# Early-fusion block on one core: transposes moved to TensorE, blocks paced over two steps, the attention quotient by logarithm and exponential

## Chip, cores and metric

The kernel runs on one core of a Trainium2 chip. The metric is the device time of one execution in microseconds (us); the profiler's record of one execution gives the rows below. Engines are called as in the profile: PE is TensorE (PEld its weight loads), DVE VectorE, ACT ScalarE, POOL GpSimd, SP SyncE, which here only issues DMAs.

## What is computed

The reference takes 64 images (3x96x96) and 64 texts of 32 tokens, and does this (cut to its core):

```python
h = patch_tokens(x) @ proj_w.T            # 256 windows of 20x20x3, 192 channels, + cls, + positions
h = concat([h, txt], 1)                   # 289 tokens of 192 channels
u = layernorm(h)
k, v = mix(u, mix_k) @ Wk.T, mix(u, mix_v) @ Wv.T
r = sigmoid(mix(u, mix_r) @ Wr.T)         # mix: x*m + x_prev*(1-m)
h = h + (r * wkv(k, v, -exp(time_decay), time_first)) @ Wo.T   # a running quotient (e1*num + e2*v)/(e1*den + e2) along the tokens
u = layernorm(h)
# 16 experts, 4 per token, chosen in 4 of 8 groups; one shared expert
y = sum_e w_e * ((silu(u @ Wu_e + bu_e) * (u @ Wg_e + bg_e)) @ Wd_e + bd_e) + shared(u)
h = h + y
```

## The kernel before

Two images make a pair (578 tokens, 5 tiles of 128 rows, `NT`), and there are 32 pairs. The kernel is a software pipeline of steps, one pair a step, and each pair is in another stage in each step. The stages are called lanes: **P** patches, **F** front (expand the patches to tokens, first layernorm, k, r, v), **W** the running quotient, the projection and the second layernorm, **S** logits and the shared expert, **R**, **Q**, **T**, **U** routing, scatter of rows to the experts and tables, **B**, **C**, **Z** collecting the experts' results with their weights ("mix") and storing. The experts' work is lane **M**: 416 blocks of 256 rows, 52 blocks for each chunk of 4 pairs, 13 blocks a step. M begins 6 steps after its pairs, lane C 11 steps after, so the first steps have no blocks and the last have only blocks and mixes.

The order on each engine is written out by a table of numbers for each engine (`PE_PLAN`, `ACT_PLAN`, `DVE_PLAN`, `POOL_PLAN`, `SP_PLAN`): the key is a place in a step of 34 units, the text the pieces of work. Negative keys lie in the step before. `program` sorts the pieces of a step, and puts the 13 blocks in at equal distances, shifted for each engine by `M_AT`. Engines take their instructions strictly in this order and wait for each other by semaphores.

All matrix products with 16-bit inputs need the rows turned, with the channels on the partitions. Before, DMA does that. For each pair there are five turns of `x1_rows` into `turned1` (read by k, v, r) and five of `x_rows` into `turned2` (read by logits and the shared expert); for each block one turn from DRAM into `xb` (4 buffers, loaded 3 blocks ahead):

```python
sp.dma_start_transpose(dst[:, :, t * 128:(t + 1) * 128], src).then_inc(done, 16)
sp.dma_start_transpose(xb[m % XBUF][:, :, :], x_dram[bass.ds(row, BLK), :]).then_inc(xb_in[m % XBUF], 16)
```

A block is, on PE, `block_up(n)` (10 matmuls of 256 columns into `upgate`) and `block_down(n-2)`: for each half of the rows one 16-bit matmul with the bias and one 32-bit matmul with `dn`, 192 columns each, into one of two banks of `y_ps`. On ACT it is `block_silu(n)` and the copy `block_out(n-2)` from `y_ps` to `y_sb`; on DVE `block_gate(n)`, which writes `act_out`. PE's `block_up(n)` waits for the silu and the gate of block n-2.

Lane W in the kernel before, for each of 3 groups of channels: `relu`, `exps` (ACT; the last of its five exponentials is exp(-r)), `shares` (POOL), `div` (DVE: den by a scan, d1, d2, and d3 = (1 + exp(-r)) * (e1*den + e2)), `rec` (DVE: `reciprocal` of 128x289), `quot` (DVE: num by a scan, t1, t3, and the product with the reciprocal). The lanes P, F, W and S share 3 banks of PSUM (`lanes_ps`), taken in turn in PE's order, so each matmul group also waits for the engine that reads the bank's last content.

Of the kernel before, what the change touches and what calls it, by code (L numbers as in the profile page):

```python
# [180 lines left out]
def program(plan, step, m_at):  # L181
# [19 lines left out]
    for i in range(PER_STEP):  # L201
        late, place = divmod(m_at + i, PER_STEP)
        m = PER_STEP * (step - int(late) - M_LAG) + i
        if 0 <= m < NB * CHUNKS:
            out.append((UNITS * place / PER_STEP, 0, "M", "", m))
    return sorted(out)


STEPS = range(-2, LAST_STEP + 1)
# [1184 lines left out]
```

## Time and profile before

| | |
|---|---|
| time, median of 2 runs | 3035.41 us (3035.26 to 3035.56) |
| the profiled execution | 3029.07 us |
| its span | 3026.6 us, 2.5 us less than its time |
| mean granted TensorE clock | 0.882 |

The span runs from the first instruction to the last; what lies around it is the 2.5 us. The stages can be told by their windows: up to 140 us weights and constants are prepared and the first pairs enter; from 140 to 513 us the steps have no blocks; from 513 to 2445 us there are 24 steps with all or nearly all lanes; up to 2675 us the lanes of the last pairs run out; up to 2863 us there are blocks and mixes; the rest is mixes alone. PE is the busiest engine (80% of the span), DVE follows (65%).

### The profile page before, as it was taken

How to read it: one execution, taken by the hardware profiler on the slowest of the kernel's cores; microseconds unless marked ns; L12 is line 12 of the kernel's file. 1: busy time of each engine (PE TensorE's matmuls, PEld its weight loads, DVE VectorE, ACT ScalarE, POOL GpSimd, SP SyncE). 2: the span in 40 equal slices, each digit the busy share in tenths (PEclk: the TensorE clock that was granted, in tenths of full speed). 3: DMA queues.
4: the chain of work that ended last, by engine and by line, in shares of the span. 5: the costliest groups of instructions: out<-in, count | busy, mean ns of one | idle time of the engine just before them, and what ended most of it. 6: DMA issues, size and time to landing. Idle time of an engine off the chain costs nothing. (4 is left out here: it accounts for less than half of the span.)

```text
span 3026.6 us, 53073 instructions
## 1 busy us (share of the span) xinstructions
PE 2407.3 (80%) x15480; PEld 1756.2 (58%) x15480; DVE 1957.2 (65%) x5154; ACT 1087.3 (36%) x2427; POOL 1547.8 (51%) x1553
## 2 busy tenths in 40 slices
PE   0677666999999999989898999899898978869800
PEld 0555555676766666666666666666666655546500
DVE  3367586767576868677785868686868776513322
ACT  1223333443444443434443444344343444223300
POOL 0011534333327574747475566657474747575555
PEclk9878778998999998989999899999999988779955
DMA  6211334565646685758676686658575866789932
GB/s 138 44 39 47 93 89 110 125 133 123 163 104 167 151 210 135 177 128 207 148 173 150 167 194 152 165 130 210 133 172 131 207 133 154 175 207 213 203 86 83
DMA packets 721499, 436.50 MB, mean 144 GB/s; under 512 B 502230, under 2 KB 694652, under 8 KB 715345
## 3 DMA queue, kind: packets, MB, share of 16 engines
q1 hardware_dynamic: 663889, 319.37, 46.8%
q0 software_dynamic: 57344, 113.75, 14.2%
q8 instruction: 146, 2.39, 0.3%
q14 instruction: 120, 0.98, 0.1%
HBM read 150.87 MB, written 193.90 MB: 114 GB/s over the span
## 5 line engine op out<-in xcount | busy, mean ns | idle before, releaser
L616 POOL DMA_INDIRECT expert_rows<-x_rows,slot_no x640 | 661.4, 1033 | 300.0 <-issue 184.4
L633 POOL DMA_INDIRECT taken<-expert_out,y_no x640 | 650.4, 1016 | 319.4 <-issue 179.4
L1311 PE MATMUL y_ps<-dn,act_out 128*128 x1664 | 529.7, 402 | 0.0
L1190 PE MATMUL lanes_ps<-patch,early_buf 120*93 120x192 f32 (+1 forms) x1920 | 340.3, 339 | 120.3 <-DMA early_buf<-in_pixels 98.5
L1190 PEld LDWEIGHTS lanes_ps<-patch,early_buf 120*93 120x93 f32 (+1 forms) x1920 | 319.8, 168 | 136.1 <-issue 100.0
L1143 DVE SCALAR_TENSOR_TENSOR acc<-taken,weight,acc 128x192 f32<-128x192 f32 (+1 forms) x640 | 223.3, 414 | 230.5 <-DMA taken<-expert_out,y_no 224.8
L752 ACT ACTIVATE y_sb<-y_ps 128x384 f32<-128x384 f32 x416 | 203.8, 490 | 393.4 <-PE y_ps L1311 273.8
L1222 PE MATMUL lanes_ps<-turned,kvr_Ah 128*128 128x289 f16 (+3 forms) x1536 | 304.0, 299 | 42.8 <-DMA turned<-x_rows 30.7
L1154 DVE SCALAR_TENSOR_TENSOR act_out<-upgate,bias_b,silu 128x256 f32<-128x256 f32 x416 | 193.1, 470 | 201.6 <-ACT silu L744 199.9
L1311 PEld LDWEIGHTS y_ps<-dn,act_out 128*128 128x128 f32 x1664 | 266.0, 201 | 85.3 <-issue 17.3
L744 ACT ACTIVATE silu<-upgate,bias_b 128x256 f32<-128x256 f32 x416 | 196.2, 472 | 294.6 <-PE upgate L1190 285.6
L591 POOL TENSOR_TENSOR rstd<-veps,half 128x5 f32<-128x5 f32 x64 | 78.8, 1231 | 423.5 <-DVE veps L894 422.6
L600 POOL TENSOR_TENSOR ev<-scan_buf,v 128x289 f32<-128x289 f32 x96 | 73.5, 765 | 428.4 <-ACT scan_buf L694 225.2
L1190 PE MATMUL upgate<-xb,up_Ah 128*128 128x256 f16 x832 | 176.3, 297 | 109.7 <-DVE act_out L1154 62.7
L1309 PE MATMUL y_ps<-bias,which 64*128 64x192 f16 x832 | 219.1, 263 | 0.0
L1222 PE MATMUL lanes_ps<-turned,kvr_Al 128*128 128x289 f16 (+3 forms) x768 | 213.7, 295 | 0.0
L1222 PE MATMUL lanes_ps<-turned,kvr_Bh 128*128 128x289 f16 (+3 forms) x768 | 213.3, 295 | 0.0
L1222 PE MATMUL lanes_ps<-turned,kvr_Bl 128*128 128x289 f16 (+3 forms) x768 | 213.2, 294 | 0.0
L1222 PEld LDWEIGHTS lanes_ps<-turned,kvr_Ah 128*128 128x128 f16 (+1 forms) x1536 | 145.0, 106 | 105.2 <-issue 59.0
L981 DVE TENSOR_TENSOR hs<-lanes_ps,hs 128x384 f32<-128x384 f32 (+1 forms) x96 | 47.0, 490 | 245.8 <-PE lanes_ps L1259 244.7
L1309 PEld LDWEIGHTS y_ps<-bias,which 64*128 64x128 f16 x832 | 77.8, 93 | 204.6 <-issue 202.3
L931 DVE RECIPROCAL mrun<-mrun 128x289 f32<-128x289 f32 x96 | 187.4, 1952 | 0.7
(225 smaller groups left out, 4966.4 us busy)
## 6 DMA issues: line engine op xcount, KB each, us to landing
expert_out<-y_sb SPq DMA_DIRECT2D x416, 192.0 KB
early_buf<-in_pixels SPq DMA_DIRECT2D x32, 1303.1 KB, 9.2
expert_rows<-expert_rows SPq DMA_DIRECT2D x128, 192.0 KB
token_sums<-hs SPq DMA_DIRECT2D x32, 480.0 KB, 3.4
acc<-token_sums SPq DMA_DIRECT2D x32, 480.0 KB, 4.3
out<-acc SPq DMA_DIRECT2D x32, 384.0 KB
expert_rows<-x_rows,slot_no POOLq DMA_INDIRECT x640
taken<-expert_out,y_no POOLq DMA_INDIRECT x640
```

What stands on the lines that cost most here:

```text
L591: pool.tensor_tensor(rstd[k][:, :], veps[k][:, :], half[:, :], ALU.pow).then_inc((pool_f, pool_w)[k], 1)
L616: pool.indirect_dma_start(out=x_dram[:, :], in_=x_rows[pair % XRING][0:rows, t, :], in_offset=None, out_offset=bass.IndirectOffsetOnAxis(a ...
L633: pool.indirect_dma_start(out=taken[j % TBUF][0:rows, t, :], out_offset=None, in_=y_dram[n // CP % Y_REGIONS][:, :], in_offset=bass.Indire ...
L744: act.activation(silu[m % 2][:, :], upgate[:, m % 2, 0, :], ACT.Silu, bias=bias_b[c % 2][:, 0, b:b + 1])\
L752: act.activation(y_sb[m % YBUF][:, :, :].rearrange("p k d -> p (k d)"), y_ps[:, m % 2, 0:2 * D], ACT.Copy)\
L931: dve.reciprocal(mrun[:, g, 1:SEQ + 1], mrun[:, g, 1:SEQ + 1]).then_inc(dve_w, 1)
L1143: dve.scalar_tensor_tensor(out=acc[0:rows, t, :], in0=taken[j % TBUF][0:rows, t, :], scalar=pick_of(weight, n, t, j)[0:rows], in1=acc[0:ro ...
L1154: dve.scalar_tensor_tensor(out=act_out[m % ABUF][:, :], in0=upgate[:, m % 2, 1, :], scalar=bias_b[c % 2][:, 1, b:b + 1], in1=silu[m % 2][: ...
L1190: mm = pe.matmul(dst, lhsT, rhs, start=(i == 0), stop=(i == len(terms) - 1))
L1222: mm = pe.matmul(out_ps[ps, k:SEQ], kvr_w[w][:, k, q, ws], turned1[:, i, cs], start=(k == 0 and m == 0), stop=(k == 1 and m == 4), skip_gr ...
L1309: pe.matmul(dst, which[c % 2][:, b:b + 1].to_broadcast([64, 128]), bias16[:, 2 * HID:2 * HID + D], start=(k == 0), stop=False, skip_group_ ...
L1311: mm = pe.matmul(dst, act_out[m % ABUF][:, k * 128:(k + 1) * 128], dn[:, e, :], start=False, stop=True, skip_group_check=True)
```

## The change

**Turns.** PE turns the rows by `transpose` (matmuls with the identity `id16`) into PSUM, and ACT copies them to SBUF. A pair has 15 such matmuls of 128 columns for `turned1` and 15 for `turned2`, in three pieces each (`turn1_0` to `turn2_2`), which take banks of `lanes_ps`. Blocks are loaded by a plain DMA into `xr` (3 buffers), turned by `block_turn` (6 matmuls into `xt_ps`) one block ahead, and copied into `xb` (2 buffers) by ACT's `block_x`. For `xt_ps`, `y_ps` shrinks from two banks to one, so `block_down(m)` waits for the copy of block m-1. The two bias matmuls of `block_down` become one with 384 columns.

**Quotient.** d3, the exponential of -r and the reciprocals are gone. ACT's `inv` takes Ln and then Exp (scale -1) of all three groups at once (128x867). DVE's new `outs` multiplies by it, and then by r, which ACT's copy from PSUM now makes by `Sigmoid`.

**Pace.** 26 blocks are placed over two steps at unequal distances (`M_TIMES`), and all five tables of order are new.

```diff
-XLEAD, XBUF, YBUF, ABUF = 3, 4, 3, 3
+XLEAD, XBUF, XT, YBUF, ABUF = 3, 3, 2, 3, 3
-M_AT = {"PE": 1.95, "ACT": 1.82, "DVE": 1.75, "SP": 2.9, "POOL": 0.3}
+M_TIMES = [9.3, 11.56, 12.26, 13.64, 16.25, 18.43, 21.5, 23.37, 24.83, 29.39, 34.05, 36.85, 38.08, 43.68, 44.47, 45.96, 47.54, 52.36, 55, 56.97, 58.57, 64.38, 67.53, 70.76, 71.89, 75.5]
+M_AT = {"SP": 9.94, "POOL": 0.78, "ACT": 6.37, "DVE": 9.67, "PE": 8.26}
...
+    start = (step - M_LAG) * UNITS
+    for k in range(-2, 2):
+        for i, t in enumerate(M_TIMES):
+            m = ((step - M_LAG) // 2 + k) * len(M_TIMES) + i
+            place = (m // len(M_TIMES)) * 2 * UNITS + t + m_at - start
...
-                    act.activation(kvr[q][:, g, :], bank(name)[:, 0:SEQ], ACT.Copy).then_inc(act_f, 1)
+                    act.activation(kvr[q][:, g, :], bank(name)[:, 0:SEQ], ACT.Sigmoid if q == "r" else ACT.Copy).then_inc(act_f, 1)
...
-                    act.activation(kvr["r"][:, g, :], kvr["r"][:, g, :], ACT.Exp, scale=-1.0).then_inc(act_w, 1)
...
+                    act.activation(dst[:, :, ts[0] * 128:ts[0] * 128 + w],
+                                   bank(f"turn{k}_{g}").bitcast(F16)[:, 0:3 * w].rearrange("p (c t) -> p c t", c=3), ACT.Copy).then_inc(mine, 1)
+                if name[:3] == "inv":
+                    dd = mrun[:, :, 1:SEQ + 1]
+                    act.wait_ge(dve_w, at(DVE["W"], "d22", n))
+                    act.activation(dd, dd, ACT.Ln).then_inc(act_w, 1)
+                    act.wait_ge(act_w, at(ACTE["W"], "ln", n))
+                    act.activation(dd, dd, ACT.Exp, scale=-1.0).then_inc(act_w, 1)
...
+            def block_x(m):
+                act.wait_ge(x_turned, m + 1)
+                if m >= XT:
+
+                    act.wait_ge(gate_ready, m - XT + 1)
+                act.activation(xb[m % XT][:, :, :], xt_ps[:, 0:3 * BLK].rearrange("p (c t) -> p c t", c=3), ACT.Copy).then_inc(x_copied, 1)
...
+                        if n == 0:
+                            block_x(0)
                         block_silu(n)
+                        if n + 1 < last:
+                            block_x(n + 1)
                         if n >= 2:
                             block_out(n - 2)
...
-                    dve.reciprocal(mrun[:, g, 1:SEQ + 1], mrun[:, g, 1:SEQ + 1]).then_inc(dve_w, 1)
...
+                if name == "outs":
+                    dve.wait_ge(act_w, at(ACTE["W"], "inv", n))
...
+                pe.wait_ge(x_copied, m + 1)
...
-                if m >= 2:
-
-                    pe.wait_ge(y_moved, m - 1)
+                if m >= 1:
+
+                    pe.wait_ge(y_moved, m)
...
                         experts[n] = block_up(n)
+                        if n + 1 < last:
+                            block_turn(n + 1)
                         if n >= 2:
                             block_down(n - 2, experts.pop(n - 2))
```

Three places of the order. The first is PE in the middle of the run, the end of a block and what follows it. `upgate` is the block's up and gate product, `y_ps` its down product, `xt_ps` the next block's turned rows. Before:

```order
L1190 MATMUL upgate<-xb,gt_Bl 128x256
L1309 MATMUL y_ps<-bias,which 128x192 [waits gated,y_moved]
L1311 ISA
L1311 MATMUL y_ps<-dn,act_out 128x192
L1309 MATMUL y_ps<-bias,which 128x192
L1311 MATMUL y_ps<-dn,act_out 128x192
```

After:

```order
L1206 MATMUL upgate<-xb,gt_Bl 128x256
L1338 MATMUL xt_ps<-id,xr 128x128 [waits x_copied,xb_in0]
L1338 MATMUL xt_ps<-id,xr 128x128 x5
L1348 MATMUL y_ps<-bias,which 128x384 [waits gated,y_moved]
L1353 ISA
L1353 MATMUL y_ps<-dn,act_out 128x192 x2
```

Six turns have come in, and one of the two bias matmuls is merged into the other, so that the two products with `dn` follow each other.

The second is ACT, where a pair's k is copied from PSUM (`k<-lanes_ps`). Before:

```order
L752 ACTIVATE y_sb<-y_ps 128x384 [waits y_out2,down_done]
L676 ACTIVATE k<-lanes_ps 128x289 [waits dve_wkv,pe_front]
L734 ACTIVATE bias_b<-route_ps 128x104 [waits gated,pe_table]
L676 ACTIVATE k<-lanes_ps 128x289 [waits dve_wkv,pe_front]
L744 ACTIVATE silu<-upgate,bias_b 128x256 [waits gated,gate_ready]
L752 ACTIVATE y_sb<-y_ps 128x384 [waits y_out0,down_done]
```

After:

```order
L727 ACTIVATE s_silu<-lanes_ps,par 128x289 [waits dve_shared,pe_shared]
L701 ACT_TABLE_LOAD
L701 ACTIVATE mrun<-mrun 128x3x289 [waits dve_wkv]
L703 ACT_TABLE_LOAD
L703 ACTIVATE mrun<-mrun 128x3x289 [waits act_wkv]
L669 ACTIVATE k<-lanes_ps 128x289 [waits dve_wkv,pe_front] x3
L669 ACT_TABLE_LOAD [waits dve_wkv]
L669 ACTIVATE r<-lanes_ps 128x289 [waits pe_front]
L669 ACTIVATE r<-lanes_ps 128x289 [waits dve_wkv,pe_front]
L752 ACT_TABLE_LOAD [waits gated]
L752 ACTIVATE silu<-upgate,bias_b 128x256 [waits gate_ready]
L760 ACTIVATE xb<-xt_ps 128x768 [waits gate_ready,x_turned]
```

`inv` (L701, L703) stands ahead of the copies, Ln and Exp and Sigmoid and Silu each have a function table loaded ahead of them, and the copy of the next block's rows (L760) follows the silu. In the whole program ACT's order has 274 table loads, before 116.

The third is DVE around the first layernorm of a pair (`hs<-lanes_ps,base` adds the expanded patches, `stats` and `mv` are its statistics) and the quotient of the pair before it (`drun`, `mrun`). Before:

```order
L931 RECIPROCAL mrun<-mrun 128x289 [waits dve_wkv]
L1154 SCALAR_TENSOR_TENSOR act_out<-upgate,bias_b,silu 128x256 [waits down_done,gate_ready,silu_done]
L880 TENSOR_TENSOR hs<-lanes_ps,base 128x384 [waits txt_in,pe_front]
L884 BN_STATS stats<-hs 128x6 [waits dve_front]
L884 BN_STATS stats<-hs 128x6
L935 SCALAR_TENSOR_TENSOR drun<-scan_buf,ev 128x289 [waits pool_wkv]
L938 TENSOR_TENSOR ev<-scan_buf,drun 128x289 [waits dve_wkv]
L940 TENSOR_TENSOR ev<-ev,k 128x289 [waits dve_wkv]
L943 TENSOR_TENSOR ev<-ev,mrun 128x289 [waits dve_wkv]
```

After:

```order
L899 TENSOR_TENSOR hs<-lanes_ps,base 128x384 [waits txt_in,pe_front]
L903 BN_STATS stats<-hs 128x6 [waits dve_front]
L903 BN_STATS stats<-hs 128x6
L899 TENSOR_TENSOR hs<-lanes_ps,base 66x192 [waits txt_in,pe_front]
L903 BN_STATS stats<-hs 66x6 [waits dve_front]
L909 COPY settled<-settled 1x1 [waits dve_front]
L911 BN_AGGR mv<-stats 128x2 x4
L911 BN_AGGR mv<-stats 66x2
L913 TENSOR_SCALAR veps<-mv 128x5 [waits dve_front]
L936 SCALAR_TENSOR_TENSOR drun<-scan_buf 128x289 [waits act_wkv]
```

The three parts of the layernorm's input now come together, ahead of the quotient, and no reciprocal stands between them.

## Rows read from the trace of the kernel before

**Rows 1.** The page, parts 1 and 2: busy time; granted clock in 40 slices.

```profile
PE 2407.3 (80%) x15480; PEld 1756.2 (58%) x15480; DVE 1957.2 (65%) x5154; ACT 1087.3 (36%) x2427; POOL 1547.8 (51%) x1553
PEclk9878778998999998989999899999999988779955
```

**Rows 2.** Windows: length, busy us of PE, PEld, DVE, ACT, POOL, clock, DMA, GB/s.

```profile
140.00:513.00 373.00, 257.98 (x1597) 196.93 (x1598) 266.95 (x677) 115.73 (x284) 125.25 (x129) 0.81 0.29 71
...
1388.00:1715.00 327.00, 292.41 (x1935) 214.15 (x1934) 238.92 (x639) 136.21 (x304) 195.87 (x193) 0.94 0.70 163
...
2445.00:2675.00 230.00, 182.33 (x1073) 121.49 (x1072) 142.53 (x405) 74.62 (x160) 142.27 (x143) 0.83 0.66 159
2675.00:2863.00 188.00, 164.69 (x951) 108.35 (x951) 61.05 (x158) 57.27 (x120) 106.42 (x111) 0.89 0.94 210
2863.00:3026.00 163.00, 5.47 (x29) 3.19 (x27) 36.05 (x104) 2.44 (x5) 96.08 (x100) 0.52 0.32 91
```

**Rows 3.** Waits of PE from 1390 to 1715 us: total, times, longest.

```profile
PE upgate L1190 <- DVE act_out L1154: 11.6, 5, 5.5
...
PE lanes_ps L1211 <- ACT v L676: 9.9, 4, 3.5
...
PE lanes_ps L1233 <- DVE y_lo L863: 7.2, 4, 2.5
```

**Rows 4.** Timeline among blocks alone: start, us, engine, what.

```profile
2755.91 0.38 PE L1190 MATMUL upgate<-xb,up_Ah 128*128 128x256 f16 x2
...
2757.10 0.25 PE L1309 MATMUL y_ps<-bias,which 64*128 64x192 f16 x1
...
2757.21 0.47 ACT L744 ACTIVATE silu<-upgate,bias_b 128x256 f32<-128x256 f32 x1 [0.60 <-PE upgate L1190]
2757.28 0.59 PE L1311 MATMUL y_ps<-dn,act_out 128*128 x2
...
2757.81 0.25 PE L1309 MATMUL y_ps<-bias,which 64*128 64x192 f16 x1
...
2757.99 0.59 PE L1311 MATMUL y_ps<-dn,act_out 128*128 x2
...
2758.42 0.38 PE L1190 MATMUL upgate<-xb,up_Ah 128*128 128x256 f16 x2
```

**Rows 5.** Timeline of PE in the projection, 32-bit products of 192 columns.

```profile
1505.41 0.49 PE L1233 MATMUL lanes_ps<-wo_B,o_B 128*128 128x192 f32 x2
1505.73 0.49 PE L1233 MATMUL lanes_ps<-wo_A,ev 128*128 128x192 f32 x2
```

**Rows 6.** Timeline of PE in the logits, 16 columns each.

```profile
1549.49 0.17 PE L1243 MATMUL lanes_ps<-gw_Bh,turned 128*128 128x16 f16 x1
1549.52 0.17 PE L1243 MATMUL lanes_ps<-gw_Bl,turned 128*128 128x16 f16 x1
```

**Rows 7.** Groups of ACT: count, busy us, mean ns, idle before.

```profile
L752 ACT ACTIVATE y_sb<-y_ps 128x384 f32<-128x384 f32 x416 | 203.8, 490 | 393.4 <-PE y_ps L1311 273.8 <-DMA expert_out<-y_sb 118.8 <-issue 0.8
...
L694 ACT ACT_TABLE_LOAD x56 | 71.8, 1283 | 1.0
...
L708 ACT ACTIVATE x_rows<-xn 128x640 f16<-128x640 f32 x64 | 47.0, 734 | 90.5 <-DVE xn L901 79.1 <-DMA expert_rows<-x_rows,slot_no 11.2
...
L695 ACT ACTIVATE r<-r 128x289 f32<-128x289 f32 x96 | 41.2, 429 | 0.0
...
L709 ACT ACTIVATE x_rows<-xn 128x320 f16<-128x320 f32 x64 | 29.1, 455 | 0.0
```

**Rows 8.** Groups of DVE, columns as in rows 7.

```profile
L931 DVE RECIPROCAL mrun<-mrun 128x289 f32<-128x289 f32 x96 | 187.4, 1952 | 0.7
...
L926 DVE SCALAR_TENSOR_TENSOR mrun<-r,mrun 128x289 f32<-128x289 f32 x96 | 45.7, 476 | 3.3
...
L943 DVE TENSOR_TENSOR ev<-ev,mrun 128x289 f32<-128x289 f32 x64 | 38.3, 598 | 2.2
```

**Rows 9.** DMA queues: packets, MB, share of 16 engines.

```profile
q1 hardware_dynamic: 663889, 319.37, 46.8%
```

More of the change, by code:

```diff
@@ L113 @@
-POOL_PLAN = {-5.16: "Q.scatter1", 1.39: "W.shares0 W.shares1 W.shares2 C.take1", 7.05: "F.rstd1", 9: "W.rstd2 C.take2 C.take3",
-            37.62: "B.take0", 42.61: "R.scatter0"}
-SP_PLAN = {-1.5: "S.turn2", 3.12: "U.tails0", 6.46: "Z.store", 8.16: "U.tails1", 12.37: "U.tails2 C.load", 19.34: "F.turn1",
-            21.24: "U.tails3", 24.12: "P.txt S.store", 33.45: "P.pixels", 38.46: "T.spread"}
+PE_PLAN = {-11.243: "S.turn2_0", -8.601: "S.turn2_1 S.turn2_2", -5.422: "S.logits0", -4.301: "S.logits1", -0.969: "F.expand0",
[3 rows of a table added]
+            31.919: "F.v2", 38.027: "T.which", 49.525: "T.bias"}
@@ L119, in choose_names @@
 def choose_names(c):
     return [c + s for s in ("thr", "gt", "eq", "cnt", "need", "cum", "le", "and", "sel")]
-PARTS = {"route1": ["lmax", "lsh", "lsum", "lrec", "score", "biased", "gsum"],
+PARTS = {"inv": ["ln", "inv"], "outs": [f"u{g}" for g in range(3)] + [f"o{i}" for i in range(4)], "route1": ["lmax", "lsh", "lsum", "lrec", "score", "biased", "gsum"],
          "route2": ["gsum_set"] + [f"gtop{t}" for t in range(RT)] + choose_names("g") + ["gbig", "masked", "masked2"],
@@ L168 @@
 READER.update({f"expand{i}": ("dve", f"h1_{i}") for i in range(3)})
+READER.update({f"turn{k}_{g}": ("act", f"turned{k}_{g}") for k in (1, 2) for g in range(3)})
 READER.update({f"{q}{g}": ("act", f"{q}{g}") for q in "kvr" for g in range(3)})
@@ L200, in program @@
                 out.append((st_, k, lane, name, step_ // CP - 1))
[L201 to L205, printed above, removed]
+    start = (step - M_LAG) * UNITS
[3 more added lines that the diff above has]
+            place = (m // len(M_TIMES)) * 2 * UNITS + t + m_at - start
+            if 0 <= place < UNITS and 0 <= m < NB * CHUNKS:
+                out.append((place, 0, "M", "", m))
     return sorted(out)
-STEPS = range(-2, LAST_STEP + 1)
+STEPS = range(-4, LAST_STEP + 3)
 def at(order, name, n):
@@ L305, in build_fusion @@
         bias_b = [sb(f"bias_b{p}", [128, 2, NB]) for p in range(2)]
-        xb = [sb(f"xb{i}", [128, 3, BLK], F16) for i in range(XBUF)]
+        xr = [sb(f"xr{i}", [128, BLK // 128, XROW], F16) for i in range(XBUF)]
+        xb = [sb(f"xb{i}", [128, 3, BLK], F16) for i in range(XT)]
         silu = [sb(f"silu{i}", [128, BLK]) for i in range(2)]
@@ L361, in build_fusion @@
         down_done, y_moved = sem("down_done"), sem("y_moved")
+        x_turned, x_copied = sem("x_turned"), sem("x_copied")
         def rows3(ap):
@@ L1224, in step @@
                     mm.then_inc(pe_f, 1)
+                if name[:4] == "turn":
+                    k, g = int(name[4]), int(name[6])
+                    ts = TILE_GROUPS[g]
+                    w = 128 * len(ts)
+                    rows, mine = ((x1_rows, pe_f), (x_rows[n % XRING], pe_s))[k - 1]
+                    if k == 1:
+                        pe.wait_ge(dve_f, at(DVE["F"], "X1_lB", n))
+                    else:
+                        pe.wait_ge(dve_w, at(DVE["W"], "X2_lB", n))
+                    for j, t in enumerate(ts):
+                        for c in range(3):
+                            mm = pe.transpose(out_ps.bitcast(F16)[:, c * w + j * 128:c * w + (j + 1) * 128],
+                                              rows[:, t, c * 128:(c + 1) * 128], id16[:, :])
+                    mm.then_inc(mine, 1)
                 if name[:4] == "proj":
@@ L1289, in block_up @@
                 e = expert_of(m)
-                x5 = [xb[m % XBUF][:, i, :] for i in (0, 1, 0, 2, 2)]
-                pe.wait_ge(xb_in[m % XBUF], 16 * (m // XBUF + 1))
+                x5 = [xb[m % XT][:, i, :] for i in (0, 1, 0, 2, 2)]
+                pe.wait_ge(x_copied, m + 1)
                 if m >= 2:
```

106 lines of the change are left out of this document (53 added, 53 removed), and 14 rows, old and new, of tables (ACT_PLAN, DVE_PLAN, PE_PLAN).

## The prediction

> **What bounds the kernel.** I read the busy times and the clock over the span first, then a table of windows by stage, then PE's waits in a steady stretch, then single blocks. PE is the busiest engine at 80% [rows 1], but that is a mean over stages. PE's 15480 matmuls are 484 a pair, so the 1935 of the window from 1388 to 1715 us are four steps of 81.8 us [rows 1, 2]. There PE is busy 292.4 of 327 us, which is 73.1 of 81.8 us a step, DVE 59.7, POOL 49.0, ACT 34.1 [rows 2]. So 24 of the steps (513 to 2445 us, 80.5 us each) are limited by what PE has to do and by 8.7 us a step in which it waits. The clock was 0.94 there: 12% of the stretch, some 10 us a step, at 1.2 instead of 2.4 GHz. Had PE worked in all of it, half of that, 5 us, would be lost; so PE's work at full clock is about 73.1 - 5 = 68 us a step, and 13.7 us of each step is waiting or slow clock. The reader is to see this in the other windows too: without blocks PE is at 69% and DVE at 72%, so these steps (62 us each) are bounded by chains between in-order engines. From 2675 to 2863 us there are 951 matmuls, which at 16 a block are 59 blocks of 3.2 us, with DMA at 0.94 of its time. At the end POOL's gathers and their mixes alone set the time [rows 2].
>
> **PE in a block.** From one up product to the next it is 2.51 us (2755.91 to 2758.42). Of that, bias to `dn` is 0.18, `dn` to the next bias 0.53, again 0.18, and 0.43 to the next up: 1.32 us [rows 4]. After, there is one bias matmul with 192 more columns. An up product is 256 columns, and ten of them take 1.07 us (the 1.19 us to the bias less a gap of about 0.1), so 192 columns are 0.08 us. Two products of that kind in sequence start 0.32 us apart [rows 5]. The new down part is 0.18 + 0.08 + 0.32 + 0.43 = 1.01 us, 0.31 less. The six turns of 128 columns are, by the same 0.107 us for 256 columns, 0.053 us each, 0.32 us, and the start of one more group that waits costs 0.1 to 0.2 us. Net +0.16 us a block, +2.1 us a step of 13 blocks. No transpose is in this trace. From below the nearest row is the spacing of 0.03 us of 16-column matmuls [rows 6], which gives 0.15 us a block less; from above each would stand alone with its 0.17 us of latency on top [rows 6], +1.0 us a block. I take 0.053, since weight loads hide even behind 16 columns in that row.
>
> **PE in the lanes.** 30 turns a step at 0.053 us are 1.6 us, and six group starts at 0.15 us are 0.9: +2.5 us. With the blocks that is +4.6 us a step, 72.6 us of work at full clock.
>
> The Trainium skill (TensorE: Matmul & The Clock Gate, Part 4: PE-mode transpose) says that a 128x128 transpose was about 275 ns in a kernel, and that transposes do not count as work for the clock gate. If its 275 ns were the spacing, 108 turns a step would be 30 us, which is an estimate from that page, and no row here shows it; the 16-column row has 170 ns of duration at a spacing of 30 ns, so I read the page's figure as a duration.
>
> **What PE no longer waits for.** Three kinds of wait make 28.7 of the 34.6 us in four steps [rows 3]. Expand waits 2.5 us a step for ACT's copy of v (L1211 on L676), which before stands behind exponentials on ACT; after, v0 and v1 follow a block directly and a block stands between expand0 and expand1, so I take that as gone. The projection waits 1.8 us a step (its row names y_lo, which is last in DVE's order behind the quotients); after, it waits for `outs`, which waits for `inv`. PE has k, r, one or two blocks and down0 between gate1 and the projection, about 12 us; ACT's `inv` takes about 4.5 us (two table loads at 1.28 [rows 7] and two passes over 867 columns at about 0.93, by the slope of 0.87 ns a column between the 640 and 320 column copies [rows 7]) and `outs` about 4, but in each second step the routing stands ahead of `outs` on DVE. I keep 1 us. The wait of the up product for the gate (L1154) is 2.9 us a step; DVE loses 5.5 us of work a step: three reciprocals of 1.95 and three d3 of 0.48 go, three products of 0.60 come [rows 8]. I keep 1.5 us. The waiting of 8.7 us becomes 8.7 - 2.5 - 0.8 - 1.4 = 4.0, plus 0.5 for new waits on ACT (below), and the slow clock, which follows waits, shrinks with it from 5 to 2.5. A step becomes 72.6 + 4.5 + 2.5 = 79.6 us, against 81.8 in that window: -2 us, over 24 steps **-48 us**.
>
> **ACT gets the work.** Per step: 13 copies of 768 columns at 0.734 + 128 x 0.00087 = 0.845 us [rows 7] are 11.0 us; the pair's turned rows 2 x (0.845 + 0.845 + 0.49) = 4.4; `inv` 1.9; 158 more table loads over 32 pairs, 4.9 at 1.28 us, 6.3; three exponentials of 0.43 go, -1.3 [rows 7]. So 34.1 becomes 56.4 of 79.6 us. That is no bound by itself, but PE's `block_up(n+1)` now needs ACT's copy, which stands behind `block_silu(n)`. In blocks alone this just fits: the silu starts 1.30 us after its up product, at 2757.21, takes 0.47, the copy 0.85, so it is over 2.62 us after the up product's start, plus a handover of about 0.05, against a PE slot of 2.51 + 0.16 = 2.67 [rows 4].
>
> The Trainium skill (ScalarE: Activation LUTs, What ACT_TABLE_LOAD costs) puts each switch at 2.66 us, since a drain of 1.38 us comes with the 1.28 us load. The row has 56 loads with 1.0 us of idle time ahead of all of them [rows 7], so I count no drain; by the page the added loads would be an estimated 13 us of ACT a step, and 63 of 80 us busy would still not be a bound by itself. It also says (Table sets: the hidden batching unit) that Ln and Exp share a set; the order has a load for each.
>
> **The steps without blocks** (six, 140 to 513 us): DVE is the busiest with 267 of 373 us [rows 2] and loses 5.5 us a step, and k no longer waits for five DMA turns in a row, but for turns on PE and three copies (2.2 us). I take 5 us a step, between 0 and 9: **-30 us**. In the run-out (2445 to 2675 us) the same for two steps: **-10**.
>
> **Blocks and mixes** (2675 to 2863 us): 59 blocks of 2.67 instead of 2.51 us cost +10; DMA, busy 0.94 of this stretch [rows 2], loses all 736 turns, which are a part of the 46.8% of the hardware queue [rows 9], so loads should no longer be late; of the 40 us above 59 x 2.51 I take back 17: **-7**. The blocks of a chunk end 13 units later in the last step (PE: 75.5 + 8.26 - 68 = 15.8 units against 2.5), so about five blocks that PE had to finish ahead of the last five pairs' mixes now run beside them: 5 x 2.7, **-14**. The mixes alone stay as they are.
>
> Sum: 3029.07 - 48 - 30 - 10 - 7 - 14 = 2920 us. The median before lies 6 us above its profiled execution, so the timed median should be **2926 us**, 3.6% less.
>
> **Rivals.** (1) PE's new work eats the gain: waits and clock stay between the old 13.7 us a step and 9. Then a step gains 0 or loses 4.6 us: 2926 + 48 = 2974 to 2926 + 48 + 110 = 3084 us. For it: in an in-order pipeline a removed wait often shows the next one behind it, and the routing on DVE now stands ahead of patch and projection. Against: expand's wait has a named cause that the order removes. 0.20. (2) **Slower:** ACT paces PE. Its place is where ACT has `inv`, k, r and v beside blocks: the copy for the next block stands behind a table load, a silu and what precedes them. About five such places a step, each late by a table load and a copy's rest, 1.5 us, cost 7.5 us a step, +180 us: 3106 us. It decides when what ACT has between two block copies lasts longer than what PE has between the two blocks: at `inv`, k, r that is about 11 us on ACT against 9 to 12 on PE. 0.11. (3) The turns cost PE twice, because it is granted 1.2 GHz during and after them: 3456 x 0.053 = +183 us, 3109 us. Slow stretches in this trace go with waits, not with short matmuls (clock 0.94 where PE is at 89%, 0.81 where it is at 69% [rows 2]). It is the page's rule on the clock gate, read as a mechanism of this kernel. 0.06. (4) More: the order closes nearly all waits, 2 us and 1 us of slow clock left, a step of 75.6: -4 x 24, about 2830 us. 0.18. My forecast, 2850 to 2974 us, has 0.45.
>
> **Numbers.** About 2% is what a measurement of this kernel can tell from no change, 2975 to 3096 us here. Faster: 0.45 + 0.18 = 0.63. Same: rival 1, 0.20. Slower: 0.11 + 0.06 = 0.17. The range of 2800 to 3060 us takes in rival 4 and most of rival 1, and leaves out the slower ones; the likeliest case alone is 2850 to 2974.
>
> **What would show it.** In the middle of the profile after, a step of 79 to 80 us with PE at 92% or more and a clock of 0.96 or more; turns 0.05 us apart; a block slot among blocks alone of 2.7 us; ACT near 70% busy; no wait of expand for v. If the up product waits for ACT's copy (`xb`), it is rival 2. If the clock falls inside blocks without a wait ahead, it is rival 3. I would be wrong above all if new waits of DVE (routing ahead of the patches) or of ACT take the place of the old ones one for one, or if the steps without blocks shrink by more than their DVE work.

## The result

The changed kernel takes 2787.16 us (median of 2 runs, 2781.86 to 2792.46) against 3035.41: ratio 0.918 [0.911, 0.926]. The forecast was 2926 us with a range from 2800 to 3060, so the sign was right, the gain of 248 us more than twice the 109 expected, and the time lies 13 us below the range.

Parts 1 and 2 of the page after, which answer to [rows 1]:

```profile
PE 2334.1 (84%) x18520; PEld 1899.6 (68%) x18520; DVE 1806.1 (65%) x5058; ACT 1726.7 (62%) x3161; POOL 1524.4 (55%) x1553
PEclk9988787899999999999999999999999999989975
```

PE executes 3040 more matmuls and is busy for 73 us less. The digits of the clock say why: from the ninth slice on the granted clock is 9 nearly everywhere, so the same products take less time. The windows after (columns as in [rows 2]; the second and third stand for the 24 steps, and 1313 to 1603 us is four of them):

```profile
130.00:501.00 371.00, 255.30 (x1800) 204.48 (x1797) 246.18 (x689) 170.05 (x338) 116.88 (x121) 0.81 0.21 56
501.00:1022.00 521.00, 488.22 (x3953) 402.86 (x3954) 362.67 (x1005) 370.35 (x675) 235.54 (x238) 0.97 0.45 133
1313.00:1603.00 290.00, 281.97 (x2319) 233.23 (x2320) 221.66 (x629) 218.54 (x399) 191.79 (x193) 1.00 0.57 171
2445.00:2677.00 232.00, 195.27 (x1454) 146.38 (x1455) 69.98 (x181) 116.17 (x209) 142.66 (x149) 0.91 0.71 209
```

A step is 290 / 4 = 72.5 us, of which PE is busy for 281.97 / 4 = 70.5 at a clock of 1.00. Against [rows 2] the span of 236 us less divides so (stages told apart by when a pair's first rows are summed on DVE; the 24 steps begin at 513 and 501 us and end at 2446 and 2257):

| stage | before, us | after, us | difference | predicted |
|---|---|---|---|---|
| up to the second pair | 140 | 130 | -10 | 0 |
| steps without blocks | 373 | 371 | -2 | -30 |
| 24 steps with blocks | 1933 | 1756 | -177 | -48 |
| run-out, blocks, mixes | 580 | 533 | -47 | -31 |

The four steps shown are 9.3 us shorter than the four of [rows 2], the mean of all 24 only 7.4 (80.5 before, 73.2 after).

PE's waits in the four steps, which answer to [rows 3]:

```profile
PE upgate L1206 <- issue: 3.0, 5, 1.0
PE upgate L1206 <- DVE act_out L1170: 2.8, 2, 1.5
PE lanes_ps L1206 <- DVE y_lo L882: 1.6, 2, 1.0
PE xt_ps L1338 <- DMA xr<-expert_rows: 0.5, 1, 0.5
PE lanes_ps L1238 <- ACT k L669: 0.2, 1, 0.2
```

Expand's wait for v is gone, and of the 11.6 us for the gate 2.8 are left. In the steps without blocks (130 to 501 us) the same view reads:

```profile
PE lanes_ps L1206 <- DVE y_lo L882: 54.1, 5, 18.7
PE lanes_ps L1252 <- DVE x_rows L970: 31.4, 6, 7.0
PE lanes_ps L1252 <- ACT s_silu L727: 13.9, 5, 2.8
```

These waits are new in kind or size, and they use up what DVE saved there: PE is idle for 116 us of this stage, and was for 115 in the kernel before. One of those for `y_lo`, in time order: GpSimd's last scatter and DVE's work behind it (start, us, what, idle before):

```profile
312.06 0.93 POOL L609 DMA_INDIRECT expert_rows<-x_rows,slot_no  x1 [0.31 <-issue]
```

```profile
314.49 0.76 DVE L946 TENSOR_TENSOR_SCAN drun<-scan_buf,ev 128x289 f32<-128x289 f32 x1 [12.62 <-POOL k L594]
...
319.17 1.53 DVE L920 TENSOR_SCALAR xn<-hs,mv,rstd 128x192 f32<-128x192 f32 x5
...
323.41 0.87 DVE L882 TENSOR_TENSOR y_lo<-lanes_ps,y_hi 93x192 f16<-93x192 f32 x3
```

DVE waits 12.62 us for the shares that GpSimd makes behind its scatters, with the norm and `y_lo` queued behind that wait; PE's wait of 18.7 us for `y_lo` ends at 323.8. Among blocks alone (columns as in [rows 4]):

```profile
2600.29 0.39 PE L1206 MATMUL upgate<-xb,up_Ah 128*128 128x256 f16 x2
...
2601.39 0.50 PE L1338 MATMUL xt_ps<-id,xr 128*128 128x128 f16 x6
2601.82 0.33 PE L1348 MATMUL y_ps<-bias,which 64*128 64x384 f16 x1
2602.08 0.92 PE L1353 MATMUL y_ps<-dn,act_out 128*128 x4
2602.91 0.39 PE L1206 MATMUL upgate<-xb,up_Ah 128*128 128x256 f16 x2
```

The slot, from one up product to the next, is 2.62 us (2600.29 to 2602.91); of it the turns take 0.43 and the down part 1.09. Groups of ACT, as in [rows 7]:

```profile
L760 ACT ACTIVATE xb<-xt_ps 128x768 f16<-128x768 f16 x416 | 335.1, 806 | 24.7 <-PE xt_ps L1338 24.4
L752 ACT ACT_TABLE_LOAD x101 | 129.6, 1283 | 1.8
...
L701 ACT ACTIVATE mrun<-mrun 128x867 f32<-128x867 f32 x32 | 29.7, 927 | 0.4
```

### The profile page after: what moved, and what is told of

The parts are those of the page before. It is cut to its first block, busy times and chain, and to the rows that moved or that the text cites. A ratio compares the mean times of both kernels' runs of the same rounds, so it can differ in the third digit from the quotient of the medians.

```text
span 2790.6 us, 60879 instructions
## 1 busy us (share of the span) xinstructions
PE 2334.1 (84%) x18520; PEld 1899.6 (68%) x18520; DVE 1806.1 (65%) x5058; ACT 1726.7 (62%) x3161; POOL 1524.4 (55%) x1553
## 4 chain that ended last, share of the span: by engine, by line
PE 50%; POOL 16%; DVE 9%; issue 7%; DMA 5%; ACT 4%; SPq 1%; POOLq 0%; DVEq 0%; ACTq 0%
PE upgate L1206 11%; PE lanes_ps L1238 10%; POOL expert_rows L609 9%; PE y_ps L1353 8%; PE lanes_ps L1206 6%; POOL taken L626 6%; PE lanes_ps L1263 4%; PE xt_ps L1338 3%; PE y_ps L1348 3%; DMA xr<-expert_rows 3%; PE lanes_ps L1289 2%; DMA taken<-expert_out,y_no 1%; PE lanes_ps L1252 1%; DVE xn L920 1%; DVE acc L1159 1%
## 5 line engine op out<-in xcount | busy, mean ns | idle before, releaser
L609 POOL DMA_INDIRECT expert_rows<-x_rows,slot_no x640 | 640.4, 1001 | 346.7 <-issue 187.5
L1206 PE MATMUL lanes_ps<-patch,early_buf 120*93 120x192 f32 (+1 forms) x1920 | 323.7, 330 | 91.2 <-DMA early_buf<-in_pixels 84.1
L1353 PE MATMUL y_ps<-dn,act_out 128*128 x1664 | 386.8, 356 | 0.0
L1159 DVE SCALAR_TENSOR_TENSOR acc<-taken,weight,acc 128x192 f32<-128x192 f32 (+1 forms) x640 | 231.6, 427 | 186.0 <-DMA taken<-expert_out,y_no 142.1
L760 ACT ACTIVATE xb<-xt_ps 128x768 f16<-128x768 f16 x416 | 335.1, 806 | 24.7 <-PE xt_ps L1338 24.4
L1206 PE MATMUL upgate<-xb,up_Ah 128*128 128x256 f16 x832 | 163.2, 278 | 84.8 <-DVE act_out L1170 43.0
L1338 PE MATMUL xt_ps<-id,xr 128*128 128x128 f16 x2496 | 211.9, 222 | 21.9 <-DMA xr<-expert_rows 21.9
L1338 PEld LDWEIGHTS xt_ps<-id,xr 128*128 128x128 f16 x2496 | 176.6, 99 | 35.9 <-DMA xr<-expert_rows 25.5
L696 ACT ACTIVATE turned<-lanes_ps 128x768 f16<-128x768 f16 (+1 forms) x192 | 128.9, 701 | 62.5 <-PE lanes_ps L1252 62.5
L1206 PE MATMUL upgate<-xb,gt_Ah 128*128 128x256 f16 x832 | 161.6, 277 | 0.0
```

The costliest lines, as they stand in the source:

```text
L609: pool.indirect_dma_start(out=x_dram[:, :], in_=x_rows[pair % XRING][0:rows, t, :], in_offset=None, out_offset=bass.IndirectOffsetOnAxis(a ...
L696: act.activation(dst[:, :, ts[0] * 128:ts[0] * 128 + w], bank(f"turn{k}_{g}").bitcast(F16)[:, 0:3 * w].rearrange("p (c t) -> p c t", c=3), ...
L760: act.activation(xb[m % XT][:, :, :], xt_ps[:, 0:3 * BLK].rearrange("p (c t) -> p c t", c=3), ACT.Copy).then_inc(x_copied, 1)
L1159: dve.scalar_tensor_tensor(out=acc[0:rows, t, :], in0=taken[j % TBUF][0:rows, t, :], scalar=pick_of(weight, n, t, j)[0:rows], in1=acc[0:ro ...
L1206: mm = pe.matmul(dst, lhsT, rhs, start=(i == 0), stop=(i == len(terms) - 1))
L1338: mm = pe.transpose(xt_ps[:, i * BLK + k * 128:i * BLK + (k + 1) * 128], xr[m % XBUF][:, k, i * 128:(i + 1) * 128], id16[:, :])
```

## The experiments

All ratios are to the kernel before on the same chip. The changed kernel has 0.918.

**The order of the mixes' gathers, in the kernel before.** In the last stage a pair took 32 us before and 26 after, which the prediction had not foreseen.

```diff
-POOL_PLAN = {..., 1.39: "W.shares0 W.shares1 W.shares2 C.take1", 7.05: "F.rstd1", ...
+POOL_PLAN = {..., 1.39: "W.shares0 W.shares1 W.shares2", 4: "C.take1", 7.05: "F.rstd1", ...
```

> The kernel before, with one change: in POOL's table the gather take0 of a pair stands ahead of take1, as in the changed kernel (before, take1 came first, though the mixes go 0, 1, 2, 3). Theory (order of gathers): each pair in the last stage takes 26 instead of 32 us, since take2 no longer waits for mix0; four or five pairs, so 24 to 30 us less, about 3008 us, and nothing in the steady steps, where POOL has idle time. Rival (the last stage is shorter in the changed kernel because DMA is free of transposes): no change, 3035 us, and still 32 us a pair.

Measured 3002.16 us, ratio 0.991 [0.988, 0.994], with 25 to 26 us a pair at the end and the 24 steps as before (1933 us). In the last stage of the kernel before (2870 to 3020 us), of this kernel (2870 to 3000) and of the changed one (2680 to 2785), GpSimd's gathers read (count, busy us, mean ns, idle before and its releaser):

```profile
L633 POOL DMA_INDIRECT taken<-expert_out,y_no x95 | 91.3, 961 | 59.1 <-DVE acc L1143 32.9 <-issue 26.2
```

```profile
L633 POOL DMA_INDIRECT taken<-expert_out,y_no x93 | 90.3, 971 | 35.3 <-issue 28.0 <-DVE acc L1143 7.3
```

```profile
L626 POOL DMA_INDIRECT taken<-expert_out,y_no x82 | 80.1, 977 | 25.0 <-issue 25.0
```

The 32.9 us that GpSimd waited for DVE's mixes came from the order of the gathers: with that alone changed 7.3 are left.

**v first, in the kernel before.** ACT copies v0 ahead of the exponentials that delay it.

```diff
-... 30.48: "F.r2", 32.63: "F.v0", 33.61: "F.v1", ...
+... 30.48: "F.r2", 31.3: "F.v0", 33.61: "F.v1", ...
```

> The kernel before, with one change: ACT copies v0 from PSUM ahead of the exponentials that stood before it, so that expand0 need not wait for it. Theory (order alone closes waits and lifts the clock): 2.1 to 3.5 us of waiting a step go, and some slow clock with them, 24 steps: 50 to 85 us less, about 2965 us, and a granted clock above 0.94 in the middle. Rival (the next wait stands behind it): the wait moves to another instruction, less than 20 us gained.

Measured 3055.57 us, ratio 1.009 [1.005, 1.012]. PE's waits from 1388 to 1715 us:

```profile
PE upgate L1190 <- DVE act_out L1154: 20.1, 6, 9.4
PE upgate L1190 <- DMA xb<-expert_rows: 7.6, 2, 4.1
PE lanes_ps L1233 <- DVE y_lo L863: 5.7, 4, 2.5
```

Expand's wait for v, 9.9 us in [rows 3], has gone from the list (2.4 us for v now stand ahead of the logits), and that for the gate has grown from 11.6 to 20.1. Neither expectation gave 26 us more. One wait taken out of an order that isn't fitted to it came back here at the next place.

**The reciprocal on DVE again, in the changed kernel.**

```diff
-                    dve.wait_ge(act_w, at(ACTE["W"], "inv", n))
+                    after_w("d22", n)
+                    for g in range(3):
+                        dve.reciprocal(mrun[:, g, 1:SEQ + 1], mrun[:, g, 1:SEQ + 1]).then_inc(dve_w, 1)
```

> The changed kernel with the quotient's inverse back on DVE: ACT's Ln and Exp over 128x867 are left out, and DVE takes three reciprocals of 128x289 (about 1.95 us each) at the head of outs. DVE gets 5.9 us more a step, ACT about 4.4 us less. Theory Q (the quotient on ACT is what closed the waits): PE waits for the projection, 3 to 5 us a step, 70 to 120 us more, about 2880 us. Theory O (PE's own work bounds a step and the order covers the rest): less than 1 us a step, under 25 us more, with the clock still at 1.00 in the middle.

Measured 2864.67 us, ratio 0.945 [0.940, 0.950], some 80 us more than the changed kernel. Four steps:

```profile
1274.00:1576.00 302.00, 286.30 (x2317) 236.39 (x2315) 243.62 (x639) 199.28 (x381) 191.85 (x193) 0.98 0.56 164
```

PE's waits in them, the longest alone:

```profile
PE lanes_ps L1266 <- ACT r L669: 5.6, 2, 2.9
```

DVE has 60.9 us a step instead of 55.4, and a step is 75.5 us instead of 72.5, though DVE is nowhere near full. Theory Q held in its time and its place, but the wait is smaller than the 3 to 5 us a step that it named. L1266 is the projection: in one of these steps it starts at 1315.00 us, the four products of `outs` end at 1314.38, and between them lies ACT's copy of the next pair's r, which overwrites what `outs` has read. PE's idle time grows from 2.0 to 3.9 us a step, and its busy time from 70.5 to 71.6 at a clock of 0.98. The 24 steps take 1810 us instead of 1756, and the steps without blocks 386 instead of 371.

**An even pace in the changed kernel.**

```diff
-M_TIMES = [9.3, 11.56, 12.26, 13.64, 16.25, ..., 75.5]
+M_TIMES = [round(9.3 + 2.615 * i, 3) for i in range(26)]
```

> The changed kernel with its 26 blocks in two steps at equal distances of 2.615 units instead of the uneven M_TIMES; all else as in the changed kernel. Theory P (the uneven pace fits blocks between the lanes' waits): 2 to 4 us of PE waiting a step come back, with slow clock behind them, 50 to 120 us more. Rival (the pace is of no weight, the other order is): within 15 us of the changed kernel's 2787 us.

Measured 2975.35 us, ratio 0.982 [0.977, 0.987]: 188 to 193 us of the 248 are gone. Four steps, and PE's waits in them:

```profile
1302.00:1629.00 327.00, 295.73 (x2313) 239.36 (x2310) 226.68 (x627) 219.16 (x398) 194.86 (x192) 0.95 0.52 152
```

```profile
PE lanes_ps L1206 <- DVE y_lo L882: 13.6, 4, 3.8
PE lanes_ps L1252 <- DVE x_rows L970: 11.4, 4, 2.9
PE lanes_ps L1238 <- ACT r L669: 3.5, 4, 0.9
```

A step is 81.8 us, as long as those four of the kernel before. Where the uneven pace has a block, PE now waits for DVE: 25.0 us for `y_lo`, which reads the patches' bank, and for `x_rows`, the rows to be turned, against 1.6. PE's busy time grows from 70.5 to 73.9 us a step by the slow clock that goes with them.

**The blocks turned by DMA again, in the changed kernel.** `block_turn` and `block_x` are left out, `xb` has 4 buffers; `y_ps` stays one bank.

```diff
-                sp.dma_start(xr[m % XBUF][:, :, :], x_dram[bass.ds(row, BLK), :].rearrange("(k p) d -> p k d", p=128))...
+                sp.dma_start_transpose(xb[m % XBUF][:, :, :], x_dram[bass.ds(row, BLK), :])...
```

> The changed kernel with only the blocks' turns given back to DMA: each block is loaded by one transposing DMA from DRAM into four buffers, and the six matmuls of block_turn and ACT's copy of 128x768 are left out; order and pace as in the changed kernel. Theory W (PE's own work bounds a step, 0.97 of it in the changed kernel): 0.43 us of turns a block go from PE, up to 5.6 us a step, 60 to 130 us less than 2787 us. Theory T (transposing DMAs are what made waits before): the loads come late, slow clock returns, 30 to 100 us more than 2787 us.

Measured 2732.24 us, ratio 0.903 [0.901, 0.905], the fastest of all. Four steps:

```profile
1213.00:1494.00 281.00, 268.30 (x2006) 212.56 (x2004) 217.47 (x628) 182.25 (x347) 190.18 (x193) 0.99 0.75 177
```

PE does 67.1 us a step instead of 70.5, a step is 70.3 us, and DMA, at 0.75, still delivers in time (2.3 us of wait for `xb` in four steps). The 24 steps take 1693 us instead of 1756, and all else is within 3 us. So in this kernel the blocks' turns on PE are a loss of 1.5 to 2%, 46 us by the ratios and 55 by the times, where theory W had expected 60 or more. What was taken out is the turns and ACT's copy behind them (ACT has 45.6 us a step instead of 54.6); which of the two costs the time was not told apart.

**The lanes turned by DMA again, in the changed kernel.** As in the kernel before, five DMAs for each of `turned1` and `turned2`, from SP's queue.

```diff
-PE_PLAN = {-11.243: "S.turn2_0", -8.601: "S.turn2_1 S.turn2_2", ...
+SP_PLAN = {-11.5: "S.turn2", 8.9: "F.turn1", ...
```

> The changed kernel with only the turns of x1_rows and x_rows given back to DMA (five transposing DMAs each for a pair); the 30 turns of a pair on PE and ACT's six copies are left out, the rest of the order is kept, so k follows the last row of its input by some 8 us of other PE work. Theory T (latency of transposing DMAs): k waits 3 to 5 us a step, and the steps without blocks become longer: 80 to 150 us more than 2787 us. Theory W (PE's work bounds): 2 us a step of turns go, up to 50 us less.

Measured 3111.46 us, ratio 1.026 [1.022, 1.029]. Waits of SP's queue and of PE from 1354 to 1700 us:

```profile
SPq L502 <- DVE x_rows L986: 54.0, 4, 15.8
...
SPq L502 <- DVE mrun L942: 25.8, 4, 6.4
```

```profile
PE xt_ps L1354 <- DMA xr<-expert_rows: 33.5, 9, 5.8
...
PE lanes_ps L1289 <- DMA turned<-x_rows: 5.8, 2, 3.0
```

A step is 86.5 us. In four of them SP stood for 80 us at the lanes' turns (line 502) with the blocks' loads behind them. That comes from the place that I had given the turns in SP's order and not from the turns themselves, so they were moved:

```diff
-SP_PLAN = {-11.5: "S.turn2", 8.9: "F.turn1", ...
+SP_PLAN = {-5.5: "S.turn2", 11.9: "F.turn1", ...
```

> The changed kernel with the lanes' turns by transposing DMAs, as in the run before with that edit, but with these turns 6 and 3 units later in SyncE's order (13 and 6 us), since SyncE stood 80 us in four steps at them with the blocks' loads behind it, and TensorE waited 33.5 us for those loads. Theory that the large price of the first version was this queue and not the turns: the waits for xr go, the step is some 75 to 78 us and the ratio 0.94 to 0.98. Rival, that the DMA turns themselves cost it (their latency on the path to k, v, r and the logits): the waits move to the turned rows and the ratio stays above 1.0.

Measured 2946.84 us, ratio 0.971 [0.966, 0.975]. A step is 78.5 us. The waits for `xr` are gone, and the first of PE's waits (1390 to 1720 us) is:

```profile
PE lanes_ps L1289 <- DMA turned<-x_rows: 22.8, 4, 8.2
```

Both theories hold a part: the place in the queue was half of the loss, and with it mended the landing of `turned2` ahead of the logits still costs 5.7 us a step. The lanes' turns on PE are worth some 5% of the time in this order.

**Two bias matmuls again, in the changed kernel.**

```diff
-                pe.matmul(y_ps[:, 0:2 * D]..., which..., bias16..., start=True, ...)
                 for k in range(2):
+                    pe.matmul(dst, which[c % 2][:, b:b + 1].to_broadcast([64, 128]), bias16[:, 2 * HID:2 * HID + D],
+                              start=(k == 0), stop=False, skip_group_check=True)
```

> The changed kernel with the one bias matmul of 384 columns in a block taken apart again into two of 192, each ahead of its product with dn; all else the same. If PE bounds the steps with blocks and the merged bias saves what the block rows say (down part 1.09 against 1.32 us), each of 416 blocks gets 0.2 to 0.3 us longer: 80 to 125 us more than 2787 us. If the merge is of no weight: within 15 us.

Measured 2853.21 us, ratio 0.942 [0.939, 0.944], some 70 us more, a little under the 80 expected. Two up products that follow each other:

```profile
2681.47 0.38 PE L1206 MATMUL upgate<-xb,up_Ah 128*128 128x256 f16 x2
...
2684.31 0.38 PE L1206 MATMUL upgate<-xb,up_Ah 128*128 128x256 f16 x2
```

The slot of a block alone is 2.84 us instead of 2.62, and 416 x 0.22 = 92 us is what it could cost if nothing hid it.

**GpSimd's scatters later, in the changed kernel.** They stand ahead of the rows that PE waits for in the steps without blocks.

```diff
-5.265: "... C.take3 W.rstd2 R.scatter0 Q.scatter1", 37.794: "B.take0"
+5.265: "... C.take3 W.rstd2 Q.scatter1", 37.794: "B.take0", 39.3: "R.scatter0"
```

> The changed kernel with one change of POOL's order: the scatter of a group's first pair (20 indirect DMAs, about 25 us) stands behind the next step's rstd1 and first two gathers' places (39.3) instead of at the end of its own step, as it did before the change (42.6). Theory S (in the steps without blocks the scatter stands ahead of shares0, and quotient, norm, turns and PE wait behind it, up to 18.7 us in a step): the six steps without blocks lose 5 to 10 us in each second step, 15 to 30 us less than 2787 us, if the steady steps stay at 72.8 us. Rival: the gathers come late in the steady steps, and it costs 0 to 60 us.

Measured 3488.18 us, ratio 1.152 [1.149, 1.154]. Each second step is 122 us; ACT's normalised rows wait for the buffer that the scatters read:

```profile
L716 ACT ACTIVATE x_rows<-xn 128x640 f16<-128x640 f32 x64 | 47.2, 738 | 826.1 <-DMA expert_rows<-x_rows,slot_no 746.0 <-DVE xn L920 80.0
```

So it doesn't answer what it was to answer, whether the scatters set the steps without blocks, but only that they can't be moved back by this much.

**The old order of gathers, in the changed kernel.**

```diff
-5.265: "W.shares1 W.shares2 C.take1 C.take2 ...
+3.7: "C.take1", 5.265: "W.shares1 W.shares2 C.take2 ...
```

> The changed kernel with one edit: GpSimd gathers the first share of a pair's mixes (take1) before the one ahead of it (take0), as the kernel before did. If that order is what made the mixes alone 32 us a pair before and 26 us after, the four pairs that are mixed alone go back to 32 us (+24 us, ratio 0.926 against 0.918) and the 24 steps with blocks, where GpSimd has slack, stay at 73 us. If the shorter mixes came from something else, nothing moves.

Measured 2966.94 us, ratio 0.979 [0.975, 0.982]. The last pairs take 32 us again, as expected, but the 24 steps grow too, from 1756 to 1870 us, which was not. The longest waits of PE, GpSimd and DVE from 1390 to 1720 us:

```profile
PE upgate L1206 <- DVE act_out L1170: 16.0, 2, 8.2
POOL taken L626 <- DVE acc L1159: 57.1, 9, 10.5
DVE acc L1159 <- DMA taken<-expert_out,y_no: 32.7, 4, 10.3
```

GpSimd waits for DVE's mix, then DVE for GpSimd's gather, and the gates of the blocks stand behind DVE's wait. In the kernel before, the swap of the two gathers had moved nothing in the steps. This edit is a larger one, though: in the changed kernel take1 stands behind two of the three `shares`, and here it stands ahead of them too, so that they start 17 us behind the first (1430.71 to 1447.69) instead of 10 (1321.61 to 1331.53 in the changed kernel). How much of the 114 us comes from that, and how much from the swap, was not told apart.

**The norm ahead of the quotient, in the version with DMA for the blocks.**

```diff
-POOL: 2.057: "W.shares0 F.rstd1"        DVE: ... W.quot0 F.norm1
+POOL: 2.057: "F.rstd1 W.shares0"        DVE: ... F.norm1 W.quot0
```

> The changed kernel with its blocks turned by DMA (2732 us) and two swaps in the order: on GpSimd rstd1 ahead of the shares of k and v (shares0), on VectorE norm1 ahead of the first quotient (quot0), so that the lanes' rows no longer stand behind the quotient's share. Theory: in the steps without blocks TensorE waited some 18 us a step for y_lo, behind exactly these, so each of them gets 2 to 6 us shorter (371 us to 340 to 360 over them), and the wait of 2.5 us per pair of steps in the steady part goes: ratio 0.885 to 0.897. Rival, that those steps are set by the scatters on GpSimd ahead of both and by the attention behind them: under 5 us in all.

Measured 2761.13 us, ratio 0.911 [0.908, 0.915]: 29 us slower than without it (0.903), and the steps without blocks did not shrink. DVE's norm from 130 to 501 us, of this kernel and then of the version without the two swaps:

```profile
L908 DVE TENSOR_SCALAR xn<-hs,mv,rstd 128x192 f32<-128x192 f32 (+1 forms) x60 | 32.1, 599 | 32.5 <-POOL rstd L583 32.5
```

```profile
L908 DVE TENSOR_SCALAR xn<-hs,mv,rstd 128x192 f32<-128x192 f32 (+1 forms) x60 | 20.4, 407 | 5.4 <-POOL rstd L583 5.4
```

The theory fell, and its rival had expected no loss: DVE now waits for rstd instead of for the shares, and its norm runs while GpSimd computes the shares and takes longer (more on this at the end). The 24 steps grow too, from 1693 to 1711 us.

**A quarter of the uneven pace in the kernel before, and half of it in the changed one.** With the whole of it the engines of the kernel before would wait for each other in a circle and never end, so a quarter was taken there. What lies between the two was not tried.

```diff
-    for i in range(PER_STEP):  ...  UNITS * place / PER_STEP
+M_TIMES = even pace + 1/4 of the changed kernel's distance from it      (kernel before)
+M_TIMES = even pace + 1/2 of the distance                              (changed kernel)
```

> The kernel before with a quarter of the changed kernel's unevenness in its blocks' places (each block moved by a quarter of its distance from the even pace, at most 0.9 of 34 units, that is 2 us). If an uneven pace pays of itself, 0.99 or less. If it only pays when it is fitted to the lanes' order, this order stays at its time: 0.995 to 1.01.

> The changed kernel with each block half way between its place and the even pace. The even pace gave 81.6 us a step, its own pace 72.7. If the loss grows with the distance from the fitted places (many small waits), about half of it: a step of some 77 us, ratio 0.945 to 0.955. If TensorE has enough work queued to take small shifts, under a quarter of it: 73 to 74.5 us, ratio 0.918 to 0.93. If only the exact order carries the gain, nearly all of it: 80 us or more, ratio above 0.965.

The first took 3028.32 us, ratio 0.998 [0.995, 1.000]: this much of it has no worth of its own that could be seen, and what a pace fitted to the old order would be worth stays open. The second took 2985.57 us, ratio 0.983 [0.980, 0.987], the same as with a wholly even pace (0.982). Its four steps and waits:

```profile
1305.00:1631.00 326.00, 293.47 (x2292) 238.52 (x2291) 226.05 (x611) 216.86 (x394) 188.82 (x189) 0.95 0.51 148
```

```profile
PE lanes_ps L1206 <- DVE y_lo L882: 13.7, 4, 3.9
PE lanes_ps L1252 <- DVE x_rows L970: 6.1, 4, 1.7
PE lanes_ps L1252 <- ACT s_silu L727: 4.8, 2, 2.4
```

Its blocks stand on average 1.0 unit of 34 (2.2 us), and most of them later, from their places, and this costs all that the even pace costs with twice the distance. So the loss doesn't grow with the shift. The places do nothing but sort, and that fits: by the tables, half of the distance already moves 15 of 26 blocks past a piece of the lanes in PE's order, and the even pace 18. It goes with which block stands between which two pieces. How much of it is the shift as a whole and how much the single distances was not told apart.

## Why the prediction was wrong

**The steady step: the term of -48 us was -177.** This is the step of the prediction that failed. It was made of three parts, for one step:

| | before | predicted | measured |
|---|---|---|---|
| PE's work at full clock | 68 | 72.6 | 70.5 |
| waits | 8.7 | 4.5 | 2.0 |
| slow clock | 5 | 2.5 | 0 |
| step | 81.8 | 79.6 | 72.5 |

The mechanism was right, the sizes were not. The waits that I had named went about as I said (expand's for v wholly, the projection's and the gate's mostly), but I took the rest as fixed and added 0.5 for new ones. With the even pace 7.8 us of wait a step and a clock of 0.95 return, so it is the fit of order and pace that closed the rest; I had only asked what the unequal distances remove by name. The clock then gave back all of its 5 us, not half. Rival 4 (nearly all waits closed, 75.6 us a step) was the case that came, with 0.18 where it deserved more, and it was itself 3 us a step too slow, mostly since PE's work was over-estimated.

**PE's work: +2.5 us instead of +4.6.** A block's slot alone grew by 0.11 (2.51 to 2.62), not 0.16, which is 0.7 us a step. The down part was 1.09 where I had 1.01, and the turns with their start 0.43 where 0.32 and 0.1 to 0.2 were expected. The rest, 1.4 us, is in the lanes' turns or in my 68, which was itself worked out from the slow clock; which of them stays open. The Trainium skill's rule (TensorE: Matmul & The Clock Gate, Part 4: PE-mode transpose) that transposes do not count for the clock gate gave rival 3. Here a step has 108 of them among 580 matmuls and the clock is 1.00: they cost no clock here, and no run shows what transposes alone would do.

**ACT: 54.6 us a step against 56.4**, 75% busy, the copy 0.806 us against 0.845. Its wait is in no row of the four steps, so rival 2 did not come. The table loads are 274 in all at 1.283 us each, as counted.

**The steps without blocks: the term of -30 us failed.** DVE lost its work there, as said (267 to 246 us), but these steps are chains, and the chain moved: PE waits up to 18.7 us for `y_lo`, behind the norm, the quotient of `quot0`, and the scatters on GpSimd. I had warned of new waits of DVE there and still priced the DVE work one for one. With the reciprocals back on DVE (5.5 us a step) the six steps take only 15 us more, half of that price. The edits that were to shorten this chain did not, so which link of it sets these steps is argued from the rows and not shown.

**Run-out, blocks and mixes: -31 predicted, -47 measured.** "The mixes alone stay as they are" failed: the new order gathers for take0 ahead of take1, and this alone is worth 28 us in the kernel before (first experiment). The terms of -10 and -7 did not come: from the end of the 24 steps to PE's last product it is 423 us before and 421 after. All the rest of the 47 lies behind that product, 158 us before and 113 after: four pairs of 32 us that now take 25.7 are 25, and the other 20 stand where I had -14 for blocks beside the mixes. The slot of blocks alone, 2.62 us, was near the 2.67 predicted.

**What of the change pays.** Taken out one at a time: the pace costs 6.4% of the time before, the lanes' turns on PE 5.2%, ACT's quotient 2.7%, the one bias matmul 2.3%, and the blocks' turns on PE, when taken out, give 1.5% back. The changed kernel's own ratio is known to 0.8% either way, so the last of these is a gain whose size is uncertain. They do not add up to the 8.2% and can't: each version but the one changed kernel runs in an order written for other durations, and what such a version would take in an order of its own was not tried. Nor was the reverse, the new order of the lanes without the new parts, so what the order alone is worth is not known.

## What to carry to other kernels

When all orders are written anew, don't price the change by the waits you can name: work out the busy time of the bound engine at full clock, take it as a real candidate for the step, and give it a chance of its own. In such an order, durations, places and pace are one thing; a mean shift of the blocks by 2.2 us cost 6%, and so did some gathers put earlier on an engine that is busy for two thirds of a step. A part that moves work onto the bound engine (the blocks' turns here) should be timed without it even if the whole is faster.

## Of the hardware

**DVE and GpSimd at once.** In the changed kernel, without blocks, GpSimd computes rstd and shares from 314.42 to 318.4 us. DVE in that time:

```profile
315.29 3.47 DVE L949 TENSOR_TENSOR ev<-scan_buf,drun 128x289 f32<-128x289 f32 x1
318.79 0.46 DVE L951 TENSOR_TENSOR ev<-ev,k 128x289 f32<-128x289 f32 x1
```

The same form takes 3.47 us beside GpSimd's elementwise work and 0.46 after it. In the run with the norm first, five pieces of the norm took 4.59 us beside the shares (376.70 to 381.22 us); alone they take 1.53.

```profile
376.75 4.59 DVE L908 TENSOR_SCALAR xn<-hs,mv,rstd 128x192 f32<-128x192 f32 x5 [3.63 <-POOL rstd L583]
```

The Trainium skill (GPSIMD Engine Reference, Key points) says that the two share their interfaces to SBUF, with contention for DVE instructions in a 2-port mode or with two inputs from SBUF. The first row agrees, with two inputs from SBUF. So does `y_lo`, one of whose two inputs is in PSUM (`lanes_ps`): 27 of them ran beside the shares in the changed kernel and kept their 0.34 us. The norm has one tensor as input, and no row shows in which mode it ran. Scans are slowed too: alone they take 0.75 us, and one in the kernel before took 3.40 beside shares that end at 1238.06 us (DVE's timeline from 1234 to 1240):

```profile
1235.28 3.40 DVE L935 TENSOR_TENSOR_SCAN drun<-scan_buf,ev 128x289 f32<-128x289 f32 x1 [0.23 <-POOL k L601]
```

**Turns on PE** of 128 columns come 56 ns apart (six take 0.50 us, one alone shows 0.222), each with its weight load. The granted clock was 1.00 in four steps with 108 of them a step, and 0.99 in the version without the blocks' 78.
